# Edges of a graph network padded to 128 instead of 256 per block of nodes

## The diff under test

The edges of a block are padded to whole tiles of 128, so that 878 tiles and 220 batches remain. Each tile has its own block number, its own sum in PSUM (`p_sum`, `p_s`) and its own addition to `acc`. In the relations' stage two tiles still go together in a step, with one PSUM buffer for each of the two. In the attention stage eight sums take turns in four banks, and their additions are split in two halves around other work of VectorE; the tile `3` is scaled by ScalarE instead of VectorE. The products with `hotT` are made tile by tile, 24 of 128 columns in place of 12 of 256, and VectorE and TensorE read eight block numbers a batch. In the node stage two buffers are put into existing rings to make room.

The parts that matter:

```diff
@@ -30,11 +30,9 @@
 EC = 832
-SG = 2
-SE = SG * P
-
-NG = (E + NB * (SE - 1)) // SE
-NTILE = NG * SG
+SE = P
+
+NTILE = (E + NB * (SE - 1)) // SE
 SLOTS = NTILE * P
...
@@ -394,10 +391,8 @@
                 link(V.tensor_copy(missing[:], missing_int[:]))
-                for i in range(2):
-                    link(V.tensor_scalar(pad_on[:, :, i], missing[:], row_at[:, i:i + 1], None, ALU.is_gt))
-                link(V.copy_predicated(runs[:, d, 0, EC:EC + 2 * NB].bitcast(I32), pad_on[:].rearrange("p b i -> p (b i)").bitcast(I32),
-                                       pad_key[:].rearrange("p b i -> p (b i)")))
+                link(V.tensor_scalar(pad_on[:], missing[:], row_at[:, 0:1], None, ALU.is_gt))
+                link(V.copy_predicated(runs[:, d, 0, EC:EC + NB].bitcast(I32), pad_on[:].bitcast(I32), pad_key[:]))
                 pairs = runs[:, d].rearrange("p b (c two) -> p b c two", two=2)
...
@@ -777,23 +774,25 @@
                     strips(k)
-                if live(k, NG):
+                if live(k, NPR):
                     if reused(k, RP):
-                        dve.wait_ge(s_sum, k - 1)
-                    for j in range(SG):
-                        V.tensor_scalar(hot[:, u % RP, j], iota_row[:], local[:, bass.ds(k * SG + j, 1)], None,
+                        dve.wait_ge(s_sum, (k - 1) * PR)
+                    for j in range(PR):
+                        V.tensor_scalar(hot[:, u % RP, j], iota_row[:], local[:, bass.ds(k * PR + j, 1)], None,
                                         ALU.is_equal).then_inc(s_hot, 1)
-                if live(k - 1, NG):
-                    b = dve.value_load(group_block[0:1, 0, bass.ds(k - 1, 1)], min_val=0, max_val=NB - 1)
+                if live(k - 1, NPR):
+                    q = k - 1
+                    blocks = [dve.value_load(tile_block[0:1, 0, q * PR + j:q * PR + j + 1], min_val=0, max_val=NB - 1) for j in range(PR)]
                     if k == 1:
                         V.tensor_copy(half(0), p_zero[:, 0].unsqueeze(1).broadcast_to([P, HALF // 512, 512])).then_inc(s_add, 1)
                         dve.wait_ge(s_set, CLEAR)
-                    dve.wait_ge(s_sum, k)
-                    dve.wait_ge(s_add, k)
-                    at = acc[:, bass.ds(b * W1, W1)]
-                    V.tensor_tensor(at, at, p_sum[:, (u + 1) % RP, D - HD:D - HD + W1], ALU.add).then_inc(s_add, 1)
-
-            all_steps(NG, RING, 1, step)
+                    for j, b in enumerate(blocks):
+                        dve.wait_ge(s_sum, q * PR + j + 1)
+                        dve.wait_ge(s_add, 1 + q * PR + j)
+                        at = acc[:, bass.ds(b * W1, W1)]
+                        V.tensor_tensor(at, at, p_sum[:, j, D - HD:D - HD + W1], ALU.add).then_inc(s_add, 1)
+
+            all_steps(NPR, RING, 1, step)
...
@@ -803,14 +802,13 @@
                 v = u % RP
-                pe.wait_ge(s_hot, k * SG + SG)
-                if reused(k, RP):
-                    pe.wait_ge(s_add, k)
-                pe.wait_ge(s_rows[u], r * (16 * SG) + 16 * SG)
-                for j in range(SG):
-                    T.matmul(p_sum[:, v, D - HD:D], hot[:, v, j], rows[u][j][:, 0:HD], start=(j == 0), stop=(j == SG - 1))
-                    m = T.matmul(p_sum[:, v, D:D - HD + W1], hot[:, v, j], rows[u][j][:, HD:W1], start=(j == 0), stop=(j == SG - 1))
-                m.then_inc(s_sum, 1)
+                pe.wait_ge(s_hot, k * PR + PR)
+                pe.wait_ge(s_rows[u], r * (16 * PR) + 16 * PR)
+                for j in range(PR):
+                    if reused(k, 1):
+                        pe.wait_ge(s_add, 1 + (k - 1) * PR + j + 1)
+                    T.matmul(p_sum[:, j, D - HD:D], hot[:, v, j], rows[u][j][:, 0:HD], start=True, stop=True)
+                    T.matmul(p_sum[:, j, D:D - HD + W1], hot[:, v, j], rows[u][j][:, HD:W1], start=True, stop=True).then_inc(s_sum, 1)
                 n = (k - OWN_AT) // OWN_EVERY
...
@@ -836,16 +834,14 @@
         b1 = sb(ctx, "b1C", [P, KF])
-        xin = sb(ctx, "xinC", [P, RING, D])
+        xin = n3 = sb(ctx, "xinC", [P, RING, D])
         inv_deg = sb(ctx, "inv_degC", [P, 2])
-        y = sb(ctx, "yC", [P, RING, D])
+        y = n3T = sb(ctx, "yC", [P, RING, D])
         yT = sb(ctx, "yTC", [P, 2, D])
         hid = sb(ctx, "hidC", [P, 2, KF * P])
         att, prod = hid[:, 0].rearrange("p (i f) -> p i f", i=2), hid[:, 1, 0:D]
         z = sb(ctx, "zC", [P, 2, D])
-        n3 = sb(ctx, "n3C", [P, D])
-        n3T = sb(ctx, "n3TC", [P, D])
         table = sb(ctx, "tableC", [P, 2, 2, ROW])
...
@@ -1139,18 +1133,19 @@
     idx = g["recs"][:].bitcast(I32)
-    group_block = g["group_block"]
+    tile_block = g["tile_block"]
     ident, iota_row, part_col = g["ident"], g["iota_row"], g["part_col"]
     sb, ps, sems = g["sb"], g["ps"], g["sems"]
     RING, R2 = 5, 2
     UNROLL = RING * R2
     TB = 2 * BT
-    GB = TB // SG
+    BANKS = 4
     H2 = 2 * H
-    GE = SG * P
-    ORDER = [0, 2, 1, 3]
-    ADDS = [H, H, 1, 1]
+    ORDER = [0, 4, 1, 5, 2, 6, 3, 7]
+    ADDS = [H, H, 1, 1, 1, 1, 1, 1]
     EACH = sum(ADDS)
+    OWN = 3
+    SCALED = [4, 5, 6, 3, 7]
     PIECES = 3
...
@@ -1188,11 +1183,11 @@
                 pool.nop(nofuse=True)
-                for n, i in enumerate(ORDER):
+                for n in range(0, TB, 2):
                     if reused(k, RING):
-                        pool.wait_ge(s_sum, (k - RING) * GB + (n + 1))
+                        pool.wait_ge(s_sum, (k - RING) * TB + (n + 2))
                         pool.nop(nofuse=True)
-                    for t in range(i * SG, i * SG + SG):
+                    for t in ORDER[n:n + 2]:
                         nc.gpsimd.indirect_dma_start(
...
@@ -1243,16 +1238,16 @@
                         act.wait_ge(s_msg, q - 1)
-                        act.wait_ge(s_msg_act, (q - 1) * (BT * H))
+                        act.wait_ge(s_msg_act, (q - 1) * (len(SCALED) * H))
                     S.activation(p_weight, p_w, ACT.Exp).then_inc(s_local, 1)
                     S.activation(weight[:, v].rearrange("p j c -> p (j c)"), p_w, ACT.Exp).then_inc(s_weight, 1)
                     S.copy(p_local.rearrange("p (d j) -> p d j", d=2), local[:, :, bass.ds(q * BT, BT)]).then_inc(s_local, 1)
                     act.wait_ge(s_weight, q + 1)
                     act.nop(nofuse=True)
-                    for j in range(BT):
-                        for h in range(H):
-                            at = rows[w][:, BT + j, h * HW:(h + 1) * HW]
-                            S.activation(at, at, ACT.Copy, scale=weight[:, v, j, H + h:H + h + 1]).then_inc(s_msg_act, 1)
+                    for t in SCALED:
+                        for c in range(t // BT * H, t // BT * H + H):
+                            at = rows[w][:, t, c % H * HW:(c % H + 1) * HW]
+                            S.activation(at, at, ACT.Copy, scale=weight[:, v, t % BT, c:c + 1]).then_inc(s_msg_act, 1)
                 if live(k - AHEAD, NBATCH):
...
@@ -1278,27 +1273,27 @@
-            def block_of(f, n):
-                d, j = ORDER[n] // 2, ORDER[n] % 2
-                return dve.value_load(group_block[0:1, d, bass.ds(f * 2 + j, 1)], min_val=0, max_val=2 * NB - 1)
-
-            def gather_sums(f, v, blocks):
-                n0 = PIECES
-                for n, i in enumerate(ORDER):
-                    d, b = i // 2, blocks[n]
-                    dve.wait_ge(s_sum, f * GB + (n + 1))
-                    if i % 2 == 0:
-                        if n == 0:
-                            dve.wait_ge(s_add, f * EACH + PIECES)
-                            dve.wait_ge(s_factor, f + 1)
+            def load_blocks(f, some):
+                if not live(f, NBATCH):
+                    return []
+                return [dve.value_load(tile_block[0:1, t // BT, f * BT + t % BT:f * BT + t % BT + 1], min_val=0, max_val=2 * NB - 1)
+                        for t in some]
+
+            def add_sums(f, v, blocks, some):
+                for n in some:
+                    d, b = ORDER[n] // BT, blocks[n]
+                    dve.wait_ge(s_sum, f * TB + (n + 1))
+                    if n < 2:
+                        dve.wait_ge(s_add, f * EACH + PIECES)
+                        dve.wait_ge(s_factor, f + 1)
                         for h in range(H):
                             at = acc[:, bass.ds(b * TW + h * HW, HW)]
-                            V.scalar_tensor_tensor(at, at, factor[:, v, d * H + h:d * H + h + 1], p_s[:, i, h * HW:(h + 1) * HW],
+                            V.scalar_tensor_tensor(at, at, factor[:, v, d * H + h:d * H + h + 1], p_s[:, n % BANKS, h * HW:(h + 1) * HW],
                                                    ALU.mult, ALU.add).then_inc(s_add, 1)
                     else:
-                        dve.wait_ge(s_add, f * EACH + PIECES + H * (d + 1))
+                        dve.wait_ge(s_add, f * EACH + PIECES + sum(ADDS[:n - 1]))
                         at = acc[:, bass.ds(b * TW, TW)]
```

(105 more changed lines are left out.)

38 lines of the change are left out of this document (17 added, 21 removed).

## The computation

```python
# layer 0: a row for each edge, chosen by its source and its type, summed at its target
h_all = jnp.einsum('nd,rdf->nrf', x, rel_W) + rel_b
msg = h_all[src, edge_type]
agg = jax.ops.segment_sum(msg, dst, num_segments=n)
...
# layer 1, once for src -> dst and once for dst -> src
h = jnp.einsum('nd,dhc->nhc', x, W)
e = jax.nn.leaky_relu(a_s[src] + a_d[dst], NEG_SLOPE)
m = jax.ops.segment_max(e, dst, num_segments=N)
ex = jnp.exp(e - m[dst])
denom = jax.ops.segment_sum(ex, dst, num_segments=N)
out = jax.ops.segment_sum(alpha[:, :, None] * h[src], dst, num_segments=N)
```

## The kernel as it stood

| what | value |
| --- | --- |
| time, median of 3 runs | 5612.07 us (5610.82 to 5624.29) |
| the profiled execution's own time | 5607.84 us |
| its span | 5606.1 us |
| busy: PE, DVE, ACT, POOL | 4836.9, 3989.4, 1992.6, 2675.1 us |
| gathers of the relations' stage (L693) | 926, 886.3 us busy |
| gathers of the attention stage (L1196) | 1856, 1784.9 us busy |

### Profiler output for the unedited kernel

The page is one execution under the profiler, slowest core; times in us unless marked ns, Lnnn a source line. Parts: engine busy times, 40 slices in busy tenths (PEclk is TensorE's granted clock), DMA queues, the critical chain, the costliest instruction groups (busy, mean ns, idle before and its releaser), DMA issues. The chain is left out here.

```text
span 5606.1 us, 91664 instructions
## 1 busy us (share of the span) xinstructions
PE 4836.9 (86%) x23609; PEld 3397.5 (61%) x23609; DVE 3989.4 (71%) x9004; ACT 1992.6 (36%) x7015; POOL 2675.1 (48%) x2795
## 2 busy tenths in 40 slices
PE   9999968888888869999996888888888788878897
PEld 4444445666666547777774666666666566666654
DVE  4888875444444445555558998989999899989843
ACT  7211110000000024444443555544555454545534
POOL 0000037777777610000006777777777777777700
PEclk9999989999999989999997998999999989999998
DMA  3322257777777731111114555555555555555713
GB/s 141 120 103 102 102 177 230 227 230 230 228 226 231 208 89 58 57 61 53 61 45 120 138 137 138 138 136 137 138 138 135 137 138 138 138 137 136 127 46 146
DMA packets 328656, 767.47 MB, mean 137 GB/s; under 512 B 64588, under 2 KB 138076, under 8 KB 321820
## 3 DMA queue, kind: packets, MB, share of 16 engines
q0 software_dynamic: 163168, 497.60, 33.0%
q1 hardware_dynamic: 130348, 174.25, 11.0%
q10 hardware_dynamic: 34704, 90.53, 4.2%
HBM read 643.30 MB, written 118.83 MB: 136 GB/s over the span
## 5 line engine op out<-in xcount | busy, mean ns | idle before, releaser
L1196 POOL DMA_INDIRECT rowsE<-gat_rows,stageE x1856 | 1784.9, 962 | 574.0 <-issue 489.3
L693 POOL DMA_INDIRECT rowsB<-rel_rows,stageB x926 | 886.3, 957 | 1101.0 <-ACT stageB L676 781.7
L1387 PE MATMUL p_sE<-rowsE,hotE 128*128 128x260 f32 x3712 | 988.0, 425 | 0.0
L1255 ACT ACTIVATE rowsE<-rowsE,weightE 128x65 f32<-128x65 f32 x3712 | 915.5, 335 | 6.1 <-issue 0.9
L1387 PEld LDWEIGHTS p_sE<-rowsE,hotE 128*128 128x128 f32 x3712 | 765.0, 211 | 133.6
L811 PE MATMUL p_sumB<-rowsB,hotB 128*128 128x256 f32 x1852 | 576.9, 393 | 199.4 <-DMA rowsB<-rel_rows,stageB 140.7
L1405 PE MATMUL p_eE<-ident,rowsE 128*8 128x128 f32 x3712 | 495.0, 292 | 277.5 <-DMA rowsE<-gat_rows,stageE 277.1
L562 PE MATMUL p_oA<-acc,hTA 128*128 128x512 f32 x1568 | 686.4, 594 | 0.0
L794 DVE TENSOR_TENSOR acc<-acc,p_sumB 128x513 f32 x463 | 319.6, 690 | 513.7 <-PE p_sumB L812 509.8
L1405 PEld LDWEIGHTS p_eE<-ident,rowsE 128*8 128x8 f32 x3712 | 342.0, 95 | 409.7 <-DMA rowsE<-gat_rows,stageE 319.0
L812 PE MATMUL p_sumB<-rowsB,hotB 128*128 128x257 f32 x1852 | 557.2, 383 | 0.0
(11 more groups left out here) (201 smaller groups left out, 6447.9 us busy)
## 6 DMA issues: line engine op xcount, KB each, us to landing
placeE<-local_rows SPq DMA_DIRECT2D x464, 128.0 KB
rel_rows<-acc ACTq DMA_DIRECT2D x49, 1024.0 KB, 3.9
rowsE<-gat_rows,stageE POOLq DMA_INDIRECT x1856
rowsB<-rel_rows,stageB POOLq DMA_INDIRECT x926, 3.8
gat_rows<-tableC ACTq DMA_DIRECT2D x98, 134.0 KB, 1.9
xinA<-in_x SPq DMA_DIRECT2D x49, 256.0 KB, 2.6
turned_rows<-hTA SPq DMA_DIRECT2D x49, 256.0 KB, 4.2
in_order<-turned_rows SPq DMA_DIRECT2D x49, 256.0 KB, 4.6
```

The source lines that it names most:

```text
L693: nc.gpsimd.indirect_dma_start(out=rows[u][j][:, 0:D], out_offset=None, in_=g["rel_rows"], in_offset=bass.IndirectOffsetOnAxis(ap=stage[:, ...
L1196: nc.gpsimd.indirect_dma_start(out=rows[u5][:, t], out_offset=None, in_=g["gat_rows"], in_offset=bass.IndirectOffsetOnAxis(ap=stage[:, u5, ...
L1255: S.activation(at, at, ACT.Copy, scale=weight[:, v, j, H + h:H + h + 1]).then_inc(s_msg_act, 1)
L1387: m = T.matmul(p_s[:, i, 0:TW], hot[:, v, i * SG + j], rows[w][:, i * SG + j, 0:TW], start=(j == 0), stop=(j == SG - 1))
```

## Timing with the edit

New time over old: 1.0434, so slower.

The changed kernel takes 5,861.03 us (median of four runs), the kernel before 5,615.73 us in the same comparison: a ratio of 1.0434, 95% interval 1.0418 to 1.0449. It is slower by about 245 us, where 62 us less were forecast.

What follows compares the result with a forecast made beforehand. GpSimd's gathers were taken to bound the relations' stage, VectorE the attention stage after the change. 5,612 us less 62 us from the relations' stage, nothing from attention, gave 5,550 us, 8 times in 10 between 5,460 and 5,670 us.

Steps and rivals of the forecast that it cites:

- Less padding shortens the relations' stage by 62 us: Relations' stage: 48 fewer gathers at 1.30 us save 62 us; VectorE's 2.0 us of a pair's 2.6 us leaves room.
- Four more additions and a quarter of the multiplication moved away: Attention stage: VectorE's batch grows from 9.1 to 10.4 us, above GpSimd's 10.1 us, so the limit passes to VectorE.
- A quarter of a microsecond of waiting: Attention stage: some remaining wait for scaled scores makes a batch 10.65 us; 220 batches take 2,343 us, as before.
- The way to a slower kernel: Attention stage: 11.8 us a batch, 2,596 us, kernel about 5,800 us; all outcomes slower by over 0.3% had 0.25.

## Looking back

### Why the prediction was wrong

It forecast 5,550 us, 62 us less; 5,861 us were measured, 245 us more. The main cause is that each tile's own block number must be read into a register: nearly twice as many reads as before, on VectorE in both stages and on TensorE in the attention stage, on top of twice the additions and half-wide score products. The engines' own instruction streams became longer than their busy time shows, and longer than the gathers that had set the pace. In the relations' stage this cost is shown by one edit: with one of the two loads of a pair moved under an addition, and nothing else, the kernel took 5,744 us instead of 5,861 us. In the attention stage it takes two edits: with TensorE's loads taken away alone (and the address arithmetic of its score products with them), 5,863 us; with VectorE's loads moved behind longer instructions alone, 5,854 us; with both, 5,713 us, 148 us of the 199 us that this stage had lost. With the score products made wide again, TensorE's loads kept, it took 5,856 us alone and 5,754 us with VectorE's loads moved. The two placements of VectorE's loads differ a little: alone, three loads stood in one place and left a new gap of 0.43 us a batch there; together with the other edit there were at most two in a place. What the better placement does alone was not measured.

The traces show why one edit alone did nothing: the two engines wait for each other once a batch. A sequencer is the part of an engine that reads the instructions in order and hands them on. TensorE's stands at a wait (L1425) until VectorE has made `change` (L1305), 1.68 us a batch in the changed kernel, and each of the 86 waits from 3500 to 4500 us ended within 0.05 us of it; VectorE's maximum (L1316) in turn needs the scores that TensorE makes just before. In the changed kernel VectorE's own reads come last, but by little: in the median batch the maximum starts 0.16 us after ScalarE has scaled the scores. With VectorE's loads moved it starts within 0.08 us of that in 84 of 86 batches, so then VectorE waits for TensorE. And how long TensorE takes depends on VectorE: behind the wait for `change` stand four reads. In the kernel with VectorE's loads moved, from 3200 to 5300 us, TensorE takes 3.55 us from its products with `change` to the score products where these begin within 0.13 us of VectorE's `change` (median of 77 batches), and 2.83 us where `change` was ready over 0.7 us earlier (12 batches); in the kernel without TensorE's loads it takes 2.5 us whether `change` came within 0.13 us or over 0.4 us earlier. So VectorE's lateness lays TensorE's reads open, and TensorE's scores then come late for VectorE.

What one such read takes, from the changed kernel's rows by line (columns: sequencer, instruction, count: duration min/median/max in ns, first and last start), for VectorE:

```profile
L1279 DVEq TENSOR_LOAD <-tile_block x1760: 296/306/324, 3060.6 to 5593.7; - x196
L1279 DVEq FUSED_REGOPS  x1760: 183/190/199, 3060.9 to 5594.0; - x196
L1279 DVEq SEQ_ASSERT  x1760: 23/23/39, 3061.2 to 5594.2; - x196
```

and for TensorE, with the address arithmetic of each score product:

```profile
L1369 PEldq TENSOR_LOAD <-tile_block x1760: 293/298/497, 3019.6 to 5557.9; - x196
L1369 PEldq FUSED_REGOPS  x1760: 146/146/165, 3020.1 to 5558.2; - x196
L1369 PEldq SEQ_ASSERT  x1760: 18/18/28, 3020.4 to 5558.4; - x196
...
L1406 PEldq FUSED_REGOPS  x5280: 46/46/56, 3025.2 to 5561.6; - x196
```

A read occupies VectorE's sequencer for 306 + 190 + 23 ns = 0.52 us, TensorE's for 298 + 146 + 18 ns = 0.46 us, and no busy time counts it. The Trainium skill, "Perfetto Trace Analysis", section "DVE / Act Engine Instruction", says of VectorE's and ScalarE's instructions that the sequencer pushes each into a queue and is then free for the next, and that the profiler shows only its run on the engine. VectorE's rows agree: the reads stand on the sequencer, and the engine's gap is about what is left when the instruction ahead is shorter than the reads behind it (two reads, 1.04 us, behind 0.47 us: a gap of 0.56 us).

Point by point:

- *Less padding shortens the relations' stage by 62 us, if the gathers still set its pace; VectorE at 2.0 us of busy time in a pair's 2.6 us leaves room.* This step failed. The sum of busy times left out the loads (0.33 to 0.39 us of a pair not covered) and the 0.22 us between the two chained additions, so a pair took 2.44 us in the median against the gathers' 2.5 us. The 3.6 us of own-weight products that TensorE makes in every eighth pair could no longer be caught up, and the stage went from 1,225 to 1,279 us. With the one load moved a pair can be done in 2.08 us, and the stage took 1,159 us, 66 us less than before the change: the saving that was forecast.
- *Four more additions and a quarter of the multiplication moved away make VectorE's batch 9.1 + 1.6 - 0.3 = 10.4 us.* Right: 911.5 us in 86.75 batches is 10.5 us. The limit did leave GpSimd. With both engines' reads relieved, this work is what is left: VectorE was busy 96% of the time, 10.84 us a batch.
- *A quarter of a microsecond of waiting comes on top: 10.65 us a batch, and the stage neither gains nor loses.* This is the step that failed most: the sum had no term for the reads, and the batch took 11.53 us, 220 x 0.88 = 194 us more, close to the 199 us that the stage lost. VectorE had 1.0 us of gaps, most of it at two places with two reads each: behind a 0.95 us multiplication and behind a 0.47 us comparison. One batch of the changed kernel, with the two places where TensorE (products with `change`) and VectorE (maximum) need each other (start us, us, instruction, idle before and its releaser):

```profile
4005.86 0.95 DVE L1348 TENSOR_TENSOR rowsE<-rowsE,p_mixE 128x780 f32<-128x780 f32 x1
4007.06 0.17 DVE L1355 TENSOR_SCALAR factorE<-p_mixE 128x8 f32<-128x8 f32 x1 [0.25 <-issue]
...
4008.62 0.21 DVE L1305 SCALAR_TENSOR_TENSOR changeE<-ident,keptE 8x8 f32<-8x8 f32 x1
4008.76 0.47 DVE L1274 TENSOR_SCALAR hotTE<-placeE,part_col 128x1024 bf16<-128x1024 bf16 x1
...
4009.06 0.29 PEld L1426 LDWEIGHTS p_mixE<-changeE,carriedE 8*128 8x128 f32 x2 [0.22 <-issue]
...
4009.17 0.59 ACT L1235 ACTIVATE scaledE<-p_eE 8x512 f32<-8x512 f32 x1 [5.52 <-PE p_eE L1417]
...
4009.79 0.69 DVE L1316 TENSOR_TENSOR p_eE<-p_eE,scaledE 8x512 f32<-8x512 f32 x1 [0.56 <-ACT scaledE L1235]
```

  The second gap is put down to ScalarE's scaled scores, and at this moment they were late too; when TensorE was made faster by leaving out its reads, half of the gap's time read "issue", that is, VectorE waited for nothing that the profile shows, and the batch was no shorter.
- *The way to a slower kernel: sums waiting for additions, narrow products, a register load for each sum, 11.8 us a batch, about 5,800 us.* Near in time (11.53 us, 5,861 us; all slower outcomes together had been given 0.25), partly by luck: the attention stage lost 199 us where this has 253 us, and the relations' stage lost 54 us where it has a saving of 62 us. Of its three parts the first did not happen in the attention stage: none of TensorE's 692 waits for additions from 3500 to 4500 us lasted longer than 0.05 us. On TensorE the narrow products and the reads between the sums show as follows, in the same batch's timeline:

```profile
4001.02 3.15 PE L1406 MATMUL p_eE<-hotTE,parts 128*8 128x128 bf16 x24 [0.20 <-issue]
...
4004.83 0.30 PEld L1382 LDWEIGHTS p_sE<-rowsE,hotE 128*128 128x128 f32 x2 [0.44 <-issue]
4005.78 0.30 PEld L1382 LDWEIGHTS p_sE<-rowsE,hotE 128*128 128x128 f32 x2 [0.66 <-issue]
...
4006.54 0.30 PEld L1382 LDWEIGHTS p_sE<-rowsE,hotE 128*128 128x128 f32 x2 [0.46 <-issue]
```

  The sums of the second half start 0.7 to 1.0 us apart; the products of the eight tiles in the kernel before followed one another in 3.77 us, 0.47 us each, with four reads hidden among them. That reads beside two tiles were hidden did not carry over to reads beside one.

What stays open: how much of TensorE's length the four reads beside the second half of its sums cost, since the run without the reads took away the address arithmetic too; whether VectorE's loads, at most two in a place, would help without any edit on TensorE; and whether the banks for the sums would limit once both engines are fast. With half of the additions left out a batch took 10.80 us, but that run made VectorE's work shorter and so brought its `change` earlier for TensorE: it does not tell the two engines apart.

### What to carry to other kernels

Count the register reads and register arithmetic of an engine's stream as instructions with a price (here about half a microsecond a read), and ask of each what longer instruction ahead of it hides it; busy time does not contain them. When a change doubles the number of data-dependent addresses, place each read behind an instruction longer than itself before judging the change. And when two engines are both above 90% and each waits for the other once a batch, relieving one can show nothing: an experiment that undoes only one part can clear a part that is guilty, so relieve both, by the same edits as alone, before dropping a theory.

### What the hardware showed that was not expected

- The 24 narrow score products of a batch took 3.15 us when each had its own 46 ns of address arithmetic, and 1.50 us in the run in which that arithmetic was done once; the products themselves are equal. Twelve products twice as wide took 1.47 us in the kernel before.
- Three reads behind a 1.20 us instruction left a gap of 0.43 us a batch, two left none: a read costs nothing only while the engine still works on what stands ahead of it.
- TensorE's reads behind a wait for VectorE are hidden or not by VectorE's timing: the same instructions took 3.55 us when VectorE's result came just in time and 2.83 us when it was over 0.7 us early (the kernel with VectorE's loads moved in the attention stage).
- TensorE's granted clock, as a mean of its two levels (2.4 and 1.2 GHz), was 0.93 of full speed in the attention stage before and 1.00 after: the busier, slower kernel had the higher clock, and 0.93 again in the run without TensorE's reads, where it waited more (1,000 us from 3500 us on in each).
